# Second attention: mask matmuls of the shifted pass replaced by selects on GpSimd

## The chip, the cores and the metric

The kernel runs on one core of one Trainium2 chip, in one launch. The metric is the device time of the launch in microseconds (us). The kernel before took 920.73 us, the median of 3 runs (919.67 to 921.72). One further execution was profiled.

## The reference

A batch of 4 sequences of 256 tokens, width 256, goes through four residual blocks, each behind a layer norm: a causal attention of 16 heads, a mixture of experts, a causal attention of 32 heads of width 8 with 8 key/value heads, and the same mixture of experts again. The change is in the third block. What it computes, cut down:

```python
q = (x @ Wq).reshape(b, s, 32, 8).transpose(0, 2, 1, 3)      # k, v: 8 heads, each used by 4 query heads
q, k = _apply_rope(q, cos, sin), _apply_rope(k, cos, sin)
scores = einsum('bhqd,bhkd->bhqk', q, k) / sqrt(8)
scores = where(causal, scores, -finfo.max)
probs = softmax(scores)
out = einsum('bhqk,bhkd->bhqd', probs, v) ... @ Wo
# fourth block
logits = xf @ router_w.T; top_vals, top_idx = top_k(logits, 2); out = sum over experts of weight * (silu(x Wg) * (x Wu)) Wd
```

## The kernel before, in words

Everything is written with explicit semaphores: each engine (TensorE or PE, VectorE or DVE, ScalarE or ACT, GpSimd or POOL, and SyncE for DMAs) runs its own list of instructions strictly in the order written, and waits for counts of the others.

The second attention (`attend_b_tensor`, `attend_b_vector`, `attend_b_scalar`) works in 32 steps n = 8b + g: batch b of 4, group g of 8, each group four heads. For a group there are two passes over the scores:

- `scores_tensor` (lines 447 to 462) writes masked scores, queries on the partitions, into three PSUM banks, and VectorE takes their negated row maxima (L595, L599). This pass runs one batch ahead: while batch b is attended, the scores of batch b+1 are made, one group in most steps, two in the step g = 0, none in g = 7, and none in the whole of batch 3.
- `shifted_tensor` (lines 500 to 518) writes the scores again with the keys on the partitions, three banks of 512 columns: banks 0 and 1 hold keys 0 to 127 of two heads each against all 256 queries, bank 2 keys 128 to 255 of four heads against queries 128 to 255. Each bank begins with one matmul that adds the mask (a table with -1e30 above the diagonal, multiplied by an identity: L500, L511); then for each head a matmul that adds the negated maxima through a selector (L505, L516) and the product of keys and queries (L507, L518).

ScalarE takes the exponential of each bank into the tile PTR, double buffered by group (L650). `pv_tensor` (L536, L540) multiplies it by the values, with a column of ones that gives the denominators; VectorE copies the result out (L620), `out_t_tensor` transposes it (L553) and VectorE divides (L627, L630).

In step n, TensorE does in this order: the shifted pass of group n, (other work of the step), the scores of the next batch, the product with the values of group n-1, the transposes of group n-2. The other work, for b > 0, is the end of batch b-1: transposes of the whole output (g = 2), its projection (g = 3, L579), the transposes of the next layer norm (g = 4, L372), the router's logits (g = 5, L1121) and the ranks of the tokens among the experts' slots (g = 6, L1133). VectorE has the matching parts: the residual and the norm (from L587), the two largest logits, the slots (up to L1167). When the slots of a batch are known, GpSimd scatters its rows into the experts' slots: `scatter_gpsimd`, eight indirect DMAs, four of L1330 (`slots_in`) and four of L1333 (`row_of_slot`). Through the whole second attention that is all that GpSimd has to do.

Batch 3 has its own end: after step 32 `finish_tensor` does the last `out_t_tensor`, then waits for the first tile of slots (a DMA from `slots_in`, which waits for the scatters), transposes it (L1375) and begins the experts of the fourth block (L1388), a stretch in which TensorE works nearly without a gap.

Of the kernel before, what the change touches and what calls it, by code (L numbers as in the profile page):

```python
# [13 lines left out]
ALU = mybir.AluOpType  # L14
# [3 lines left out]
P = 128  # L18
# [74 lines left out]
def build_hybrid(nc, dr, out):  # L93

    ctx = ExitStack()
    with ctx:
# [3 lines left out]
        def sem(name):  # L100
            return ctx.enter_context(nc.semaphore(name))
# [156 lines left out]


        s_const = sem("s_const")  # L260
        s_x = [sem(f"s_x{b}") for b in range(B)]
        s_wa = sem("s_wa")
        s_wc = sem("s_wc")
        s_wb = sem("s_wb")
# [7 lines left out]
        def named(prefix, names):  # L272
            return {n: sem(f"{prefix}_{n}") for n in names.split()}
# [6 lines left out]

        AN = ("placed scores maxima lo max_t max_e shifted exps pv pv_e out_t "
              "divided all_t all_e projected added")
        AT = {0: named("at0", AN), 2: named("at2", AN + " values")}


        PA = named("pa", "item evac_s evac_v summed placed_k")
# [190 lines left out]
        def shifted_tensor(l, b, g):  # L477


            s = AT[l]  # L480
            G, q, k, v, hd, scale, wo = heads(l, b)
            bank, nT = banks(l, g, True), nTs[b % 2]
            if g == 0:
                nc.tensor.wait_ge(s["max_e"], b + 1)
            if g == 0 and b == 0 and l == 2:
                nc.tensor.wait_ge(PB["vall"], 1)
                nc.tensor.wait_ge(PB["prod"], B + 1)

            def free(i):

                if l == 2:
                    later(nc.tensor, s["exps"], max(3 * (b * G + g - 1) + i + 1, 0))
                elif i == 0 and g < 2:
                    nc.tensor.wait_ge(s["maxima"], (b + 1) * 3 * G)
                elif i == 0:
                    nc.tensor.wait_ge(s["exps"], b * 3 * G + 3 * (g - 1))

            for i in range(2):
                free(i)
                nc.tensor.matmul(bank[i][:, :].rearrange("p (n s) -> p n s", n=2)[:, :, 0:P], identb[:, :],  # L500
                                 masks[:, 1, None, 0:P].broadcast_to([P, 2, P]),
                                 start=True, stop=False, skip_group_check=True)
                for j in range(2):
                    h = 4 * g + 2 * i + j
                    nc.tensor.matmul(bank[i][:, j * S:(j + 1) * S], sel[:, h:h + 1].broadcast_to([PARTS * 32, P]),  # L505
                                     nT[:, :], start=False, stop=False, skip_group_check=True)
                    last = nc.tensor.matmul(bank[i][:, j * S:(j + 1) * S], k(h)[:, 0:P], q(h)[:, :],  # L507
                                            start=False, stop=j == 1, skip_group_check=True)
                last.then_inc(s["shifted"], 1)
            free(2)  # L510
            nc.tensor.matmul(bank[2][:, :].rearrange("p (n s) -> p n s", n=4), identb[:, :],  # L511
                             masks[:, 1, None, 0:P].broadcast_to([P, 4, P]),
                             start=True, stop=False, skip_group_check=True)
            for j in range(4):
                h = 4 * g + j
                nc.tensor.matmul(bank[2][:, j * P:(j + 1) * P], sel[:, h:h + 1].broadcast_to([PARTS * 32, P]),  # L516
                                 nT[:, P:S], start=False, stop=False, skip_group_check=True)
                last = nc.tensor.matmul(bank[2][:, j * P:(j + 1) * P], k(h)[:, P:S], q(h)[:, P:S],  # L518
                                        start=False, stop=j == 3, skip_group_check=True)
            last.then_inc(s["shifted"], 1)  # L520

        def pv_tensor(l, b, g):

            s = AT[l]
            G, q, k, v, hd, scale, wo = heads(l, b)
            va, n = values_of(l, b), g % 2
            nc.tensor.wait_ge(s["exps"], b * 3 * G + 3 * (g + 1))
            later(nc.tensor, s["pv_e"], b * G + g)
            if g == (2 if l else 0):
                later(nc.tensor, s["added"], b)  # L530
            if g == 0 and l == 0:
                nc.tensor.wait_ge(PA["evac_s"], (b + 1) * len(BY_S))
            elif g == 0:
                nc.tensor.wait_ge(s["values"], b + 1)
            for j in range(4):
                nc.tensor.matmul(BK[6][32 * j:32 * j + 32, 0:S], va[:, 0, v(4 * g + j), :],  # L536
                                 PT[:, n, j // 2, (j % 2) * S:(j % 2 + 1) * S],
                                 start=True, stop=False, skip_group_check=True, tile_position=(0, 32 * j))
            for j in range(4):
                last = nc.tensor.matmul(BK[6][32 * j:32 * j + 32, P:S], va[:, 1, v(4 * g + j), :],  # L540
                                        PT[:, n, 2, j * P:(j + 1) * P],
                                        start=False, stop=True, skip_group_check=True, tile_position=(0, 32 * j))
            last.then_inc(s["pv"], 1)
# [236 lines left out]
        def attend_b_vector():  # L780
            for g in range(GB):
                maxima_vector(2, 0, g)
            nc.vector.wait_ge(PB["stored0"], 16 * 3)
            nc.vector.wait_ge(PB["stored1"], 16 * (PARTS + 1))
            parts_vector(2, 0)
            for n in range(RUN + 1):
                b, g = n // GB, n % GB
                ahead = scores_in(n)
                if g == 0 and ahead:
                    maxima_vector(2, *ahead.pop(0))  # L790
                if g == 3 and b > 0:
                    add_vector(2, b - 1)
                    stats_vector(3, b - 1, (AT[2]["added"], b))
                if g == 4 and b > 0:
                    normed_vector(3, b - 1)
                for bb, gg in ahead:
                    maxima_vector(2, bb, gg)
                if g == GB - 1 and b < B - 1:
                    parts_vector(2, b + 1)
                if g == 5 and b > 0:  # L800
                    logits_vector(3, b - 1)
                if g == 6 and b > 0:
                    slots_vector(3, b - 1)
                if n >= 1:
                    pv_vector(2, (n - 1) // GB, (n - 1) % GB)
                if n >= 2:
                    divide_vector(2, (n - 2) // GB, (n - 2) % GB)
                if g == 5 and b > 0:
                    largest_vector(3, b - 1)
                if g == 6 and b == B - 1:  # L810
                    full_tiles_vector(3)

        def attend_b_scalar():
            max_scalar(2, 0)
# [802 lines left out]
        def _(sp):  # L1617
            xd = dr["x"].rearrange("(t p) d -> p t d", p=P)
            for t in range(0, NT, 2):
                sp.dma_start(xres[:, t:t + 2, :], xd[:, t:t + 2, :]).then_inc(s_x[t // 2], 16)  # L1620
            for dst, src in ((ident[:, :], "ident"), (identb[:, :].bitcast(U16), "identb"), (masks[:, :, :].bitcast(U16), "masks"),
                             (sel[:, :].bitcast(U16), "sel"), (rope[:, :, :], "rope_a")):
                sp.dma_start(dst, dr[src]).then_inc(s_const, 16)
# [53 lines left out]
        @block.gpsimd  # L1677
        def _(pool):
            pool.memset(zeros, 0.0).then_inc(s_init, 1)
            pool.memset(vaug[:, :], 1.0).then_inc(s_init, 1)  # L1680
            pool.memset(vaug2, 1.0).then_inc(s_init, 1)
            pool.memset(R1[0:32, 0:2 * HA * S], 0.0).then_inc(s_init, 1)
            pool.memset(room(EVEN, 2 * HA * S)[0:32, :], 0.0).then_inc(s_init, 1)
            pool.wait_ge(s_init, INIT)
            pool.wait_ge(s_wc, 16 * 6)
            pool.dma_start(xs_d.rearrange("(p n) d -> p (n d)", p=P).rearrange("p (c m) -> p c m", c=FILLS),
                           zeros[:, None, :].broadcast_to([P, FILLS, FILL])).then_inc(s_slots, 16)
            for b in range(B):
                project_a_gpsimd(b)
                if b == 1:  # L1690
                    number_unused(1)
                if b > 1:
                    scatter_gpsimd(1, b - 2)
            scatter_gpsimd(1, B - 2)
            experts_gpsimd(1)
            combine_gpsimd(1)
            pool.wait_ge(AT[0]["pv"], B * GA)
            pool.memset(vaug[:, 0:512], 1.0).then_inc(s_init, 1)
            project_b_gpsimd()
            for b in range(B - 1):  # L1700
                scatter_gpsimd(3, b)
            experts_gpsimd(3)
            combine_gpsimd(3)

        @block.vector
        def _(dve):
            norm_vector(0, lambda b: (s_x[b], 16))
            dve.wait_ge(LN[0]["transposed"], B)
            dve.memset(nparts[:, :, :, :], 0.0)
            dve.wait_ge(s_const, 16 * 5)  # L1710
# [136 lines left out]
```

## Time and profile before

| | |
|---|---|
| median of 3 runs | 920.73 us |
| profiled execution | 918.71 us, of which 916.5 us are the span |
| PE busy | 794.6 us (87% of the span) |
| DVE, ACT, POOL busy | 365.2, 290.3, 224.1 us |
| chain that ended last | PE 80%, DVE 8%, DMA 5% |
| second attention | from about 529 us to about 694 us of the span |

A row of a group of instructions names line, engine, operation, output<-input with shapes and count, then busy time and mean duration, then the idle time of the engine just before them and what ended it. A row of the timeline gives start, duration (of the whole run of instructions where the row ends in xN), engine, line and operation, and in brackets the idle time before it. Matmuls overlap in the pipeline: the distance from one start to the next is what one costs TensorE, not its duration.

### The profile page before, as it was taken

The page shows a single profiled execution, that of the slowest core. Times are in us where ns is not written, and L with a number is a line of the kernel's source. Part 1 is how long each engine was busy: PE and PEld are TensorE (multiplying, and loading weights), DVE is VectorE, ACT ScalarE, POOL GpSimd, SP SyncE. Part 2 cuts the span into 40 slices and gives each one's busy share as a digit, 9 for nine tenths or more (in the row PEclk, how much of TensorE's full clock was granted, in tenths as well). Part 3 has the DMA queues.
Part 4 walks back from the last instruction along what each step waited for, and adds up shares of the span by engine and source line. Part 5 has one row for each costly group of instructions (what it writes and reads, how often), then busy time and mean ns, then how long its engine had stood idle before and what let it go on. Part 6 is the DMA issues. An engine that isn't in the chain of part 4 may idle for free.

```text
span 916.5 us, 14815 instructions
## 1 busy us (share of the span) xinstructions
PE 794.6 (87%) x5020; PEld 604.0 (66%) x5021; DVE 365.2 (40%) x902; ACT 290.3 (32%) x527; POOL 224.1 (24%) x260
## 2 busy tenths in 40 slices
PE   1989799999989999999955389989897999999990
PEld 0767677777767677777744257767664767777760
DVE  8445154543633322222236476676543421221212
ACT  1101203114233343433313214445463234334321
POOL 8351004333131511211223400011302421211212
PEclk9999899999999999999986779999998999999995
DMA  6962913213963216100221631211311111001004
GB/s 185 415 144 83 330 78 86 65 39 94 353 201 90 64 35 232 40 24 33 63 69 41 196 80 34 52 43 41 128 39 57 58 35 34 29 29 34 29 18 143
DMA packets 48123, 88.09 MB, mean 96 GB/s; under 512 B 8913, under 2 KB 37329, under 8 KB 45937
## 3 DMA queue, kind: packets, MB, share of 16 engines
q1 hardware_dynamic: 36743, 54.56, 21.2%
q0 software_dynamic: 7568, 30.97, 9.2%
q10 hardware_dynamic: 3760, 1.87, 0.7%
q8 instruction: 33, 0.54, 0.3%
q14 instruction: 19, 0.16, 0.1%
HBM read 52.04 MB, written 35.03 MB: 95 GB/s over the span
## 4 chain that ended last, share of the span: by engine, by line
PE 80%; DVE 8%; DMA 5%; issue 2%; ACT 2%; POOL 1%; SPq 0%; ACTq 0%; POOLq 0%; DVEq 0%
PE bank L1388 24%; PE bank L1415 13%; PE bank L883 9%; PE bank L462 4%; PE bank L507 4%; PE bank L1401 4%; PE bank L518 2%; PE bank L452 2%; PE bank L536 2%; PE bank L505 2%; PE bank L579 2%; DVE stat L327 2%; DVE XN L599 1%; DMA PTR<-rows_out 1%; PE bank L553 1%
## 5 line engine op out<-in xcount | busy, mean ns | idle before, releaser
L1388 PE MATMUL bank<-wgu,R 128*128 x736 | 225.5, 459 | 0.5 <-ACT R L1423 0.4
L1388 PEld LDWEIGHTS bank<-wgu,R 128*128 128x128 f32 x736 | 137.8, 193 | 65.9 <-issue 3.7
L1415 PE MATMUL bank<-R 112*128 (+1 forms) x552 | 127.0, 379 | 1.2 <-ACT R L1437 1.2
L1415 PEld LDWEIGHTS bank<-R 112*128 112x128 f32 (+1 forms) x552 | 104.4, 190 | 22.3 <-issue 1.7
L1453 DVE TENSOR_TENSOR R<-R,bank 128x344 f32<-128x344 f32 x92 | 47.1, 512 | 180.4 <-PE bank L1388 169.8
L650 ACT ACTIVATE PTR<-bank 128x512 f32<-128x512 f32 x144 | 83.5, 597 | 98.8 <-PE bank L507 83.3
L1364 POOL DMA_INDIRECT rows_out<-R,XN x46 | 45.8, 996 | 169.4 <-ACT R L1445 157.8
L1460 DVE COPY R<-bank 112x512 f32<-112x512 f32 x46 | 31.7, 690 | 103.8 <-PE bank L1401 103.8
L599 DVE TENSOR_REDUCE XN<-bank 128x2 f32<-128x512 f32 x96 | 63.1, 684 | 11.0 <-PE bank L462 11.0
L1431 ACT ACTIVATE R<-bank 128x344 f32<-128x344 f32 x92 | 41.8, 457 | 76.8 <-PE bank L1388 76.6
L1445 ACT ACTIVATE R<-bank 128x256 f32<-128x256 f32 x46 | 17.7, 384 | 146.8 <-PE bank L1415 146.8
L1356 POOL DMA_DIRECT2D XN<-row_of_slot x46 | 26.3, 572 | 138.2 <-issue 135.5
L1330 POOL DMA_INDIRECT slots_in<-R,stat x16 | 15.5, 970 | 176.8 <-DVE stat L1167 173.2
L926 POOL TENSOR_TENSOR R<-wgu 128x256 f32<-128x256 f32 x32 | 23.2, 724 | 120.0 <-DVE wgu L898 120.0
L595 DVE TENSOR_REDUCE XN<-bank 128x4 f32<-128x512 f32 x48 | 33.1, 689 | 44.8 <-PE bank L452 44.7
L505 PE MATMUL bank<-XN,sel_sb 96*128 96x256 bf16 x192 | 49.6, 276 | 0.0
L1401 PE MATMUL bank<-ident_sb,R 128*112 128x128 f32 (+1 forms) x276 | 40.6, 274 | 4.5 <-issue 4.2
L883 PE MATMUL bank<-xnT,R 128*128 128x256 f32 (+2 forms) x176 | 42.4, 398 | 2.3 <-DVE wgu L898 1.5
L372 PE MATMUL bank<-ident_sb,XN 128*128 128x128 f32 x40 | 8.9, 368 | 38.7 <-DVE XN L352 38.7
L883 PE MATMUL bank<-wgu,R 96*128 96x256 f32 (+1 forms) x176 | 40.7, 384 | 0.8 <-issue 0.8
L1401 PEld LDWEIGHTS bank<-ident_sb,R 128*112 128x112 f32 (+1 forms) x276 | 32.3, 135 | 11.6 <-issue 4.6
L883 PEld LDWEIGHTS bank<-xnT,R 128*128 128x128 f32 (+2 forms) x176 | 32.1, 187 | 11.8 <-issue 5.8
(167 smaller groups left out, 1284.1 us busy)
## 6 DMA issues: line engine op xcount, KB each, us to landing
wgu<-in_wgu SPq DMA_DIRECT2D x10, 1376.0 KB, 11.3
slots_in<-PTR POOLq DMA_DIRECT2D x1, 9088.0 KB, 26.1
row_of_slot<-in_unused POOLq DMA_DIRECT2D x2, 4544.0 KB, 17.8
R<-slots_in SPq DMA_DIRECT2D x46, 128.0 KB, 2.0
wgu<-R SPq DMA_DIRECT2D x32, 128.0 KB, 2.4
R<-R SPq DMA_DIRECT2D x32, 128.0 KB, 2.4
PTR<-rows_out SPq DMA_DIRECT2D x16, 256.0 KB, 3.2
R<-in_wd SPq DMA_DIRECT2D x8, 448.0 KB, 6.0
```

Source lines behind the costliest of these rows:

```text
L462: last = nc.tensor.matmul(bank[1 + i][:, j * S:(j + 1) * S], q(h)[:, P:S], k(h)[:, :], start=False, stop=j == 1, skip_group_check=True)
L505: nc.tensor.matmul(bank[i][:, j * S:(j + 1) * S], sel[:, h:h + 1].broadcast_to([PARTS * 32, P]), nT[:, :], start=False, stop=False, skip_g ...
L507: last = nc.tensor.matmul(bank[i][:, j * S:(j + 1) * S], k(h)[:, 0:P], q(h)[:, :], start=False, stop=j == 1, skip_group_check=True)
L599: nc.vector.tensor_reduce(nmax[:, 1, 4 * g + 2 * i:4 * g + 2 * i + 2], bank[1 + i][:, :].rearrange("p (n s) -> p n s", n=2), AX, ALU.max, ...
L650: nc.scalar.activation(PT[:, g % 2, i, :], banks(l, g, True)[i][:, :], ACT.Exp, scale=scale).then_inc(s["exps"], 1)
L883: last = nc.tensor.matmul(dst, w, r, start=kk in (0, None), stop=kk in (1, None))
L1364: g.indirect_dma_start(y_d[:, :], bass.IndirectOffsetOnAxis(ap=rows[:, p:p + 1], axis=0), yo[:, p, :], None).then_inc(s[f"ys{p}"], 16)
L1388: last = nc.tensor.matmul(BK[2 * half + gu][:, 0:IH], xsT[:, p, kk, :], wgu[:, bass.ds(e * (KD * GU) + (kk * GU + gu * I + half * IH), IH) ...
L1401: last = nc.tensor.transpose(BK[4 + c // 4][0:CH[c], (c % 4) * P:(c % 4 + 1) * P], hh[:, CO[c]:CO[c] + CH[c]], ident[:, :])
L1415: last = nc.tensor.matmul(down_bank(i)[:, 0:D], hT[0:CH[c], p, c, :], wd[0:CH[c], bass.ds(e * (6 * D) + c * D, D)], start=c == 0, stop=c == 5)
L1431: a.activation(sg[:, half * IH:(half + 1) * IH], BK[2 * half][:, 0:IH], ACT.Silu).then_inc(s["silu"], 1)
L1453: v.tensor_tensor(hh[:, half * IH:(half + 1) * IH], sg[:, half * IH:(half + 1) * IH], BK[2 * half + 1][:, 0:IH], ALU.mult).then_inc(s["hid ...
```

## The change

The shifted pass of the second attention has no mask matmuls any more; the first attention keeps them. The scores above the diagonal therefore go unmasked through the exponential, and GpSimd then sets the exponentials above the diagonal to zero in place, with two `affine_select` instructions per group: one over the four diagonal blocks of banks 0 and 1 (128 partitions, 4 x 128 elements), once the second exponential of the group is done, one over bank 2 (128 x 512), once the third is done. The product with the values waits for the selects (semaphore `selected`) where it waited for the exponentials. On GpSimd a new `attend_b_gpsimd` issues the selects of group n in order of n and, behind those of g = 6 of a batch b > 0, the scatters of batch b-1. The scatters of batch 3 stay in `experts_gpsimd`. To have a semaphore free, the loads of the input x of batches 1 to 3 share one, and the first norm of batch 1 waits for all three.

```diff
-        s_x = [sem(f"s_x{b}") for b in range(B)]
+        s_x = [sem("s_x0"), sem("s_x123")]
...
+            masked = l == 0
+
             for i in range(2):
                 free(i)
-                nc.tensor.matmul(bank[i][:, :].rearrange("p (n s) -> p n s", n=2)[:, :, 0:P], identb[:, :],
-                                 masks[:, 1, None, 0:P].broadcast_to([P, 2, P]),
-                                 start=True, stop=False, skip_group_check=True)
+                if masked:
+                    nc.tensor.matmul(...same as before...)
                 for j in range(2):
                     h = 4 * g + 2 * i + j
                     nc.tensor.matmul(bank[i][:, j * S:(j + 1) * S], sel[:, h:h + 1].broadcast_to([PARTS * 32, P]),
-                                     nT[:, :], start=False, stop=False, skip_group_check=True)
+                                     nT[:, :], start=not masked and j == 0, stop=False, skip_group_check=True)
...
-            nc.tensor.wait_ge(s["exps"], b * 3 * G + 3 * (g + 1))
+            if l == 0:
+                nc.tensor.wait_ge(s["exps"], b * 3 * G + 3 * (g + 1))
+            else:
+                nc.tensor.wait_ge(s["selected"], 2 * (b * G + g + 1))
...
+        def select_gpsimd(n):
+
+            s = AT[2]
+            pt = PT[:, n % 2, :, :]
+            wide = pt[:, 0:2, :].rearrange("p b (j s) -> p (b j) s", j=2)[:, :, 0:P]
+            narrow = pt[:, 2, :].rearrange("p (j s) -> p j s", j=4)
+            for block, at in ((wide, 2), (narrow, 3)):
+                nc.gpsimd.wait_ge(s["exps"], 3 * n + at)
+                nc.gpsimd.affine_select(block, block, pattern=[[0, 4], [1, P]], compare_op=ALU.is_ge, fill=0.0,
+                                        base=0, channel_multiplier=-1).then_inc(s["selected"], 1)
+
+        def attend_b_gpsimd():
+            for n in range(RUN):
+                select_gpsimd(n)
+                b, g = n // GB, n % GB
+                if g == 6 and b > 0:
+                    scatter_gpsimd(3, b - 1)
...
-            for b in range(B - 1):
-                scatter_gpsimd(3, b)
+            attend_b_gpsimd()
...
-            norm_vector(0, lambda b: (s_x[b], 16))
+            norm_vector(0, lambda b: (s_x[0], 16) if b == 0 else (s_x[1], 16 * 3))
```

How the instructions stand on GpSimd, before, from the last work ahead of the second attention to the first two scatters:

```order
L1015 TENSOR_TENSOR PTR<-PTR 128x256
L1017 MEMSET R 32x5120 [waits pb_summed]
L1330 DMA slots_in<-R,stat 9088x256 [waits ff3_rows,ff3_consts,ff3_slot]
L1330 DMA slots_in<-R,stat 9088x256 x3
L1333 DMA row_of_slot<-wb,stat 9088x128 x4
L1330 DMA slots_in<-R,stat 9088x256 [waits ff3_slot]
```

Nothing stands between the scatters of two batches. After, on GpSimd around the first scatters (steps 14 and 15; `ff3_slot` is signalled by VectorE's L1167, which is L1192 in the changed file, and L828 is the select):

```order
L828 AFFINE_SELECT PTR<-PTR 128x4x128 [waits at2_exps]
L828 AFFINE_SELECT PTR<-PTR 128x512 [waits at2_exps]
L1355 DMA slots_in<-R,stat 9088x256 [waits ff3_rows,ff3_consts,ff3_slot]
L1355 DMA slots_in<-R,stat 9088x256 x3
L1358 DMA row_of_slot<-wb,stat 9088x128 x4
L828 AFFINE_SELECT PTR<-PTR 128x4x128 [waits at2_exps]
L828 AFFINE_SELECT PTR<-PTR 128x512 [waits at2_exps]
```

The selects of step 15 stand behind the eight scatters, and so do those of steps 23 and 31. On TensorE, before, the transposes of one step and the shifted pass of the next (the names: identb_sb the identity, XN the maxima, PTR the exponentials):

```order
L553 MATMUL bank<-ident_sb,XN 128x128 [waits at2_divided,at2_pv_e]
L553 MATMUL bank<-ident_sb,XN 128x128
L500 MATMUL bank<-masks_sb,identb_sb 128x2x128 [waits at2_exps]
L505 MATMUL bank<-XN,sel_sb 128x256
L507 MATMUL bank<-wgu 128x256
```

and the product with the values, which stands at the end of the step:

```order
L457 MATMUL bank<-masks_sb,identb_sb 128x2x128 [waits at2_maxima]
L462 MATMUL bank<-R 128x256 x2
L536 MATMUL bank<-PTR,vaug 32x256 [waits at2_pv_e,at2_exps]
L536 MATMUL bank<-PTR,vaug 32x256 x3
L540 MATMUL bank<-PTR,vaug 32x128 x4
```

After, on TensorE from the end of a step's scores into the next shifted pass:

```order
L543 MATMUL bank<-PTR,vaug 32x256 [waits at2_pv_e,at2_selected]
L543 MATMUL bank<-PTR,vaug 32x256 x3
L547 MATMUL bank<-PTR,vaug 32x128 x4
L560 MATMUL bank<-ident_sb,XN 128x128 [waits at2_pv_e]
L560 MATMUL bank<-ident_sb,XN 128x128
L508 MATMUL bank<-XN,sel_sb 128x256 [waits at2_exps]
L510 MATMUL bank<-wgu 128x256
```

The mask matmul at the head of each bank is gone, and the product with the values waits for `at2_selected`. The order on VectorE, ScalarE and SyncE is the same as before.

## Rows read from the trace of the kernel before

**Rows 1.** Groups of instructions, 545 to 690 us: line, engine, operation, count | busy, mean | idle
```profile
L650 ACT ACTIVATE PTR<-bank 128x512 f32<-128x512 f32 x96 | 55.4, 597 | 59.8 <-PE bank L507 57.1 <-PE bank L518 0.7
L500 PE MATMUL bank<-masks_sb,identb_sb 128*128 128x256 bf16 x64 | 17.8, 278 | 0.5 <-ACT XN L637 0.5
L511 PE MATMUL bank<-masks_sb,identb_sb 128*128 128x512 bf16 x32 | 12.5, 389 | 0.0
```
**Rows 2.** Timeline, one shifted pass: start, duration, engine, line, operation
```profile
602.65 0.27 PE L500 MATMUL bank<-masks_sb,identb_sb 128*128 128x256 bf16 x1
602.76 0.28 PE L505 MATMUL bank<-XN,sel_sb 96*128 96x256 bf16 x1
...
603.75 0.38 PE L511 MATMUL bank<-masks_sb,identb_sb 128*128 128x512 bf16 x1
...
603.97 0.22 PE L516 MATMUL bank<-XN,sel_sb 96*128 96x128 bf16 x1
```
**Rows 3.** Chain of work that ended last, batch 1: start, duration, what
```profile
594.49 0.70 DVE xres L587
...
599.93 0.63 PE bank L372 x4
```
**Rows 4.** Waits of PE, 535 to 700 us: total, times, longest
```profile
PE bank L372 <- DVE R L352: 2.9, 2, 1.5
...
PE bank L1133 <- DVE wb L1154: 0.7, 3, 0.2
```
**Rows 5.** Timeline of POOL, first and last of the eight scatters of a batch
```profile
613.97 0.99 POOL L1330 DMA_INDIRECT slots_in<-R,stat  x1 [93.78 <-DVE stat L1167]
...
622.92 0.96 POOL L1333 DMA_INDIRECT row_of_slot<-wb,stat  x1 [0.30 <-issue]
...
662.94 0.97 POOL L1333 DMA_INDIRECT row_of_slot<-wb,stat  x1 [0.30 <-issue]
684.51 0.97 POOL L1330 DMA_INDIRECT slots_in<-R,stat  x1 [20.61 <-DVE stat L1167]
...
693.42 0.96 POOL L1333 DMA_INDIRECT row_of_slot<-wb,stat  x1 [0.30 <-issue]
```
**Rows 6.** Timeline of PE, products of groups 15, 23, 31, and the experts' start
```profile
621.12 0.64 PE L536 MATMUL bank<-PTR,vaug 128*32 128x256 f32 x8
...
659.62 0.64 PE L536 MATMUL bank<-PTR,vaug 128*32 128x256 f32 x8
...
688.84 0.64 PE L536 MATMUL bank<-PTR,vaug 128*32 128x256 f32 x8 [1.19 <-DVE XN L620]
...
690.71 0.41 PE L553 MATMUL bank<-ident_sb,XN 128*128 128x128 f32 x2 [0.65 <-DVE XN L630]
...
694.61 0.66 PE L1375 MATMUL bank<-ident_sb,R 128*128 128x128 f32 x2 [3.49 <-DMA R<-slots_in]
```
**Rows 7.** Timeline of PE, its first work after a pause ahead of step 0
```profile
543.17 0.45 PE L473 MATMUL bank<-identb_sb,XN 128*96 128x128 bf16 x2 [2.36 <-DVE XN L613]
```
**Rows 8.** Stretches: busy PE, PEld, DVE, ACT, POOL, granted clock, DMA, GB/s
```profile
548.00:550.00 2.00, 2.00 (x19) 1.67 (x18) 0.30 (x1) 1.31 (x3) 0.00 (x0) 0.71 0.00 0
694.00:695.00 1.00, 0.39 (x2) 0.29 (x2) 0.00 (x0) 0.00 (x0) 0.38 (x1) 0.50 0.56 184
...
699.00:700.00 1.00, 1.00 (x4) 0.72 (x3) 0.00 (x0) 0.46 (x1) 0.00 (x0) 0.83 0.02 1
```
**Rows 9.** Groups of POOL's instructions over the span, same columns as rows 1
```profile
L1698 POOL MEMSET vaug<- 128x512 f32 x1 | 0.5, 529 | 0.0
L926 POOL TENSOR_TENSOR R<-wgu 128x256 f32<-128x256 f32 x32 | 23.2, 724 | 120.0 <-DVE wgu L898 120.0
```
**Rows 10.** Timeline, start of the kernel, GpSimd beside VectorE
```profile
4.58 6.91 POOL L1682 MEMSET R<- 32x8192 f32 x1
4.82 6.70 DVE L327 TENSOR_SCALAR stat<-stat 128x2 f32<-128x2 f32 x1
```
**Rows 11.** DMA issues, 0 to 20 us: count, KB each, median us to landing
```profile
xres<-in_x SPq DMA_DIRECT2D x4, 256.0 KB, 3.7
```

More of the change, by code:

```diff
@@ L282, in build_hybrid @@
               "divided all_t all_e projected added")
-        AT = {0: named("at0", AN), 2: named("at2", AN + " values")}
+        AT = {0: named("at0", AN), 2: named("at2", AN + " values selected")}
         PA = named("pa", "item evac_s evac_v summed placed_k")
@@ L496, in free @@
                     nc.tensor.wait_ge(s["exps"], b * 3 * G + 3 * (g - 1))
+            masked = l == 0
             for i in range(2):
                 free(i)
-                nc.tensor.matmul(bank[i][:, :].rearrange("p (n s) -> p n s", n=2)[:, :, 0:P], identb[:, :],
-                                 masks[:, 1, None, 0:P].broadcast_to([P, 2, P]),
-                                 start=True, stop=False, skip_group_check=True)
+                if masked:
+                    nc.tensor.matmul(bank[i][:, :].rearrange("p (n s) -> p n s", n=2)[:, :, 0:P], identb[:, :],
+                                     masks[:, 1, None, 0:P].broadcast_to([P, 2, P]),
+                                     start=True, stop=False, skip_group_check=True)
                 for j in range(2):
@@ L510, in shifted_tensor @@
             free(2)
-            nc.tensor.matmul(bank[2][:, :].rearrange("p (n s) -> p n s", n=4), identb[:, :],
-                             masks[:, 1, None, 0:P].broadcast_to([P, 4, P]),
-                             start=True, stop=False, skip_group_check=True)
+            if masked:
+                nc.tensor.matmul(bank[2][:, :].rearrange("p (n s) -> p n s", n=4), identb[:, :],
+                                 masks[:, 1, None, 0:P].broadcast_to([P, 4, P]),
+                                 start=True, stop=False, skip_group_check=True)
             for j in range(4):
@@ L516, in shifted_tensor @@
                 nc.tensor.matmul(bank[2][:, j * P:(j + 1) * P], sel[:, h:h + 1].broadcast_to([PARTS * 32, P]),
-                                 nT[:, P:S], start=False, stop=False, skip_group_check=True)
+                                 nT[:, P:S], start=not masked and j == 0, stop=False, skip_group_check=True)
                 last = nc.tensor.matmul(bank[2][:, j * P:(j + 1) * P], k(h)[:, P:S], q(h)[:, P:S],
@@ L1619, in _ @@
             for t in range(0, NT, 2):
-                sp.dma_start(xres[:, t:t + 2, :], xd[:, t:t + 2, :]).then_inc(s_x[t // 2], 16)
+                sp.dma_start(xres[:, t:t + 2, :], xd[:, t:t + 2, :]).then_inc(s_x[min(t // 2, 1)], 16)
             for dst, src in ((ident[:, :], "ident"), (identb[:, :].bitcast(U16), "identb"), (masks[:, :, :].bitcast(U16), "masks"),
```

## The prediction

> **What bounds the kernel now.** I read the page first: TensorE is busy for most of the span, and the chain that ended last runs on it. The second attention decides, so I read its groups of instructions next. ScalarE is idle ahead of its exponentials for 59.8 us of this stretch, nearly all of it ended by the matmul L507 of the shifted pass [rows 1]: the exponentials wait for TensorE, not the other way round. So shortening the shifted pass can pay. Then I read the chain through the stage, to find the steps in which something else ends last. In batches 1 to 3 there are three: from the end of the projection (g = 3) VectorE adds, norms and takes maxima from 594.49 us until TensorE starts the norm's transposes at 599.93 [rows 3], and TensorE waits for them [rows 4]; at g = 6 TensorE waits for the counts before the ranks [rows 4]; and then for the slots. Last I read GpSimd: it is free until the slots of a batch are known, and then issues eight scatters back to back, first start 613.97, last start 622.92, 0.30 us between two [rows 5]. One scatter thus takes (622.92 - 613.97) / 7 = 1.28 us of GpSimd, eight take 9.9 us.
>
> **The mask matmuls.** Removed are two L500 and one L511 in each of 32 steps: 64 and 32 instructions [rows 1]. Their durations (278 and 389 ns) overlap with the neighbours; what one costs is the distance to the next start: 602.76 - 602.65 = 0.11 us and 603.97 - 603.75 = 0.22 us [rows 2]. A step gets 2 x 0.11 + 0.22 = 0.44 us shorter, all 32 together 14.1 us. That is the ceiling. It counts only where TensorE ends last:
> - Steps 0 to 7: all eight. Step 0 runs at half the clock (the granted clock is back only within 548 to 550 us [rows 8]), so it saves 0.88 us.
> - Batches 1 to 3, g = 4: the chain on VectorE from the projection on is not shortened, so TensorE only waits 0.44 us longer for L352 [rows 4]. The same at g = 6, where it already waits up to 0.2 us for L1154 [rows 4] and the shifted pass stands right ahead. Nothing gained.
> - Steps 15, 16, 23, 24 and 31: swallowed by the stalls below.
> - What is left of batch 1 is 8, 9, 10, 11, 13; of batch 2, 17, 18, 19, 21; of batch 3, 25, 26, 27, 29.
>
> Together 7 + 5 + 4 + 4 = 20 steps of 0.44 us and one of 0.88: -9.7 us.
>
> **The price of a select.** No row shows one. From below: a memset of 128 x 512 took 0.529 us, one write per element; from above: a TENSOR_TENSOR of 128 x 256 took 0.724 us with two reads and a write, so 512 elements would take about 1.45 [rows 9]. A select reads once and writes once, between the two; I take 0.95 us, 1.9 us per group, and keep 0.53 and 1.45 as ends. The Trainium skill, "GPSIMD Engine Reference" (Elementwise, side-by-side cycle accounting), gives 769 ns as measured for 512 elements in a tight loop without branches; with that price each of the three stalls below would be about 0.4 us shorter and the sum about 1 us lower. No row here shows that price.
>
> In an ordinary step the selects are covered. In the steps without scores (the tightest), TensorE has between the end of the shifted pass n-1 and the product of group n-1 only the product before it (about 0.8 us), two transposes (0.37) and the shifted pass n, now 1.32: 2.5 us. The exponentials end about 0.9 us after the shifted pass, so with 0.95 us the second select ends near 2.0 to 2.4. With scores there is over 1 us more. From about 1.1 us per select that cover is gone.
>
> **The new wait: selects queued behind scatters.** The selects of groups 15, 23 and 31 stand behind the eight scatters, and the product with the values of these groups waits for them; everything later on TensorE is queued behind that product. The slots' signal does not come earlier relative to what precedes it.
> - Group 15: the scatters end at 622.92 + 0.96 = 623.88 [rows 5]; 0.30 to the next instruction, 1.90 for the selects, 0.10 to wake TensorE: 626.2. Before, the product started at 621.12 [rows 6]. +5.1 us.
> - Group 23: 662.94 + 0.97 + 2.30 = 666.2 against 659.62 [rows 5, 6]: +6.6 us. More than for group 15, since no scores are made in batch 3.
> - Group 31: 693.42 + 0.96 + 2.30 = 696.7. Before, the product was at 688.84 and the last transpose at 690.71, 1.87 us later, and TensorE then only waited for the slots' DMA until 694.61 [rows 6]. Now that DMA is there in time, and the product is late: 696.7 + 1.87, plus 0.8 and 0.5 for product and transposes at half the clock, gives L1375 at 699.9, 5.2 us later. Of that 1.1 us comes back, as below: +4.1 us.
>
> The clock. After a pause of 2.36 us TensorE resumed at 543.17 [rows 7], and the granted clock was back at full within 548 to 550 us; the mean of 0.71 there puts it at 549.2, 6.0 us after the resumption. After the pause that ended at 694.61 it was at 0.50, and by the mean of 0.83 in 699 to 700 back at 699.3, 4.7 us after [rows 6, 8]. These levels are 1.2 and 2.4 GHz. In the stalls of groups 15 and 23 TensorE would have nothing for some 6 and 7 us, at places where it runs at full clock today. So each is followed by 4.7 to 6 us at half the clock, which loses half of that, 2.4 to 3.0; I take 2.7 each, +5.4 us. For group 31 the pause exists already; TensorE is awake 3 us before L1375, so the dense work of L1388 meets the low clock for a shorter time, which is the 1.1 us above.
>
> **Two smaller terms.** A small VectorE instruction, TENSOR_SCALAR on 128 x 2 elements in SBUF, took 6.70 us beside a memset on GpSimd that ran from 4.58 for 6.91: it ended when the memset ended [rows 10]. So some VectorE work cannot run beside GpSimd's work on SBUF. The Trainium skill, "SBUF — State Buffer" (Who interferes with whom), calls it an exclusive lock on a port pair shared by the two, held for a whole instruction; by that rule, which the row agrees with, each select can hold up the norm, the largest logits and the slots. In this stage the selects fall mostly ahead of these chains (the exponentials are late in the same steps), so I take one third of a select in each of the three batches, +1.0 us, with ends 0 and 4. The wait for x: the four loads are issued by 2.9 us and land in 3.7 us [rows 11], so by about 6.6; VectorE's next work is held by the memset until 11.5 anyway [rows 10]. Nothing; without that cover it would cost up to 2 us once.
>
> **Sum.** -9.7 + 5.1 + 6.6 + 4.1 + 5.4 + 1.0 = +12.5 us. Against the profiled execution, 918.71, that is 931.2; the median of the runs is 2.0 above the profiled one, so the forecast is 933. The experts behind it are bound by TensorE and give nothing back.
>
> **The rivals.**
> - The scatters don't hold the selects (faster). If GpSimd starts the selects of groups 15, 23 and 31 beside the scatters' descriptor work, no product is late and the clock never falls. Then 25 or 26 of the 32 steps count, -11.4 + 1.0: about 910. It decides from the point where the selects end within 6.6 us of the slots' signal instead of 12. Against it: the eight scatters follow one another at 1.28 us, though nothing but GpSimd's order separates them [rows 5]. 8%.
> - The stalls are there but mild: selects near 0.53 us (3 x 2 x 0.42 = -2.5), and the clock holds through the pauses or returns sooner (-5.4). Then +3 to +6, about 922 to 927. For it: the pause ahead of 543.17 came behind looser work than the new pauses will. 15%.
> - GpSimd becomes a bound in every step: selects of 1.45 us, as two TENSOR_TENSOR of half the size. The stalls grow by 3 x 1.0; in the steps without scores the product waits some 0.85 us more (7, 25, 26, 27, 29: 4.3), and VectorE is held 3 us more. +10.3 on the forecast: about 943. For it: a select has to work out an index for each element, which neither end of my bounds does. 17%.
> - The forecast, with its own range 927 to 940: 60%.
>
> The range 925 to 944 holds the forecast's case, most of the mild one and half of the heavy one. Measurement tells 0.2%, 1.8 us, from no change. Faster by more than that: 8%. Within: the lowest corner of the mild case, 5%. Slower: 87%.
>
> **What would show it.** In the profile after: no L500 or L511 in the second attention, 0.44 us less from shifted pass to shifted pass in batch 0; selects of about 0.95 us each; the selects of groups 15, 23 and 31 starting 0.3 us behind the last scatter; TensorE with three waits for GpSimd, some 6, 7 and 7 us long, and a granted clock of 0.50 behind the first two for about 5 us. The forecast is wrong if TensorE never waits for a select, if the selects take under 0.5 or over 1.4 us, or if the clock stays at full through the pauses.

## The result and the profile after

The changed kernel took 930.78 us, the median of 4 runs (925.23 to 934.86), against 920.2 us of the kernel before beside it: the ratio on record is 1.0135, with a 95% interval of 1.0104 to 1.0167, so 12 us slower. The medians by themselves lie 10.6 us apart (1.0115), inside that interval; differences from the changed kernel below start from 1.0135 and would be about 2 us smaller from the medians. The profiled execution took 930.94 us, its span is 929.2. The four runs spread over 9.6 us, those of before over 2.2. The fastest has the highest mean granted clock and the slowest the lowest: 0.947 at 925.2, 0.935 and 0.933 at 930.9 and 930.6, 0.930 at 934.9.

The groups of the second attention, which answer to [rows 1] (columns as there):

```profile
L657 ACT ACTIVATE PTR<-bank 128x512 f32<-128x512 f32 x95 | 50.9, 598 | 60.9 <-PE bank L510 60.4 <-PE bank L522 0.5
L828 POOL TENSOR_SCALAR_AFFINE_SELECT PTR<-PTR 128x512 f32<-128x512 f32 x64 | 39.6, 640 | 107.7 <-ACT PTR L657 107.7
```

L500 and L511 are gone from this stretch; there are 64 selects of 640 ns in the mean. What TensorE waited for between 535 and 715 us (total, times, longest), against [rows 4]:

```profile
PE bank L543 <- POOL PTR L828: 18.5, 3, 8.5
PE bank L372 <- DVE R L352: 4.7, 3, 2.2
PE bank L1158 <- DVE wb L1179: 3.3, 3, 1.1
```

Three waits for a select, 18.5 us in all, that did not exist. The wait for the norm's L352 grew from 2.9 to 4.7 us, the one for the counts (L1133 before, L1158 now) from 0.7 to 3.3. The timeline of GpSimd around the first scatters, which answers to [rows 5]:

```profile
601.56 1.22 POOL L828 TENSOR_SCALAR_AFFINE_SELECT PTR<-PTR 128x512 f32<-128x512 f32 x2 [3.90 <-ACT PTR L657]
605.98 0.99 POOL L1355 DMA_INDIRECT slots_in<-R,stat  x1 [3.20 <-DVE stat L1192]
...
614.91 0.97 POOL L1358 DMA_INDIRECT row_of_slot<-wb,stat  x1 [0.30 <-issue]
615.90 2.39 POOL L828 TENSOR_SCALAR_AFFINE_SELECT PTR<-PTR 128x512 f32<-128x512 f32 x4
```

The selects of group 15 start 0.02 us behind the last of eight scatters, and those of group 16 follow at once, four in 2.39 us. TensorE's products of groups 15, 23 and 31, and the start of the experts, against [rows 6]:

```profile
617.17 1.08 PE L543 MATMUL bank<-PTR,vaug 128*32 128x256 f32 x8 [4.86 <-POOL PTR L828]
...
664.25 1.08 PE L543 MATMUL bank<-PTR,vaug 128*32 128x256 f32 x8 [5.19 <-POOL PTR L828]
...
702.88 1.08 PE L543 MATMUL bank<-PTR,vaug 128*32 128x256 f32 x8 [8.49 <-POOL PTR L828]
...
706.11 0.63 PE L1400 MATMUL bank<-ident_sb,R 128*128 128x128 f32 x2
```

Each product lasts 1.08 us instead of 0.64: it runs at the low clock. L1400, which in [rows 6] ended a wait of 3.49 us for the slots' DMA, now starts with no wait for it. The stretches, against [rows 8] (busy PE, PEld, DVE, ACT, POOL, granted clock):

```profile
614.00:616.00 2.00, 0.00 (x0) 0.00 (x0) 0.00 (x0) 0.00 (x0) 1.68 (x3) 0.61 0.15 49
616.00:618.00 2.00, 0.83 (x8) 0.40 (x12) 0.00 (x0) 0.00 (x0) 2.00 (x4) 0.50 0.10 33
618.00:620.00 2.00, 2.00 (x19) 1.27 (x12) 0.85 (x3) 0.31 (x1) 0.29 (x1) 0.50 0.04 8
620.00:622.00 2.00, 2.00 (x19) 1.63 (x18) 0.00 (x0) 1.51 (x3) 0.29 (x1) 0.68 0.00 0
...
710.00:712.00 2.00, 2.00 (x5) 1.29 (x4) 0.00 (x0) 0.46 (x1) 0.00 (x0) 0.50 0.02 7
712.00:714.00 2.00, 2.00 (x8) 1.32 (x8) 0.51 (x1) 0.22 (x1) 0.00 (x0) 0.64 0.00 0
```

Behind the first stall the clock is back at about 621.3, 4.1 us after TensorE resumed, behind the second at 672.5, 8.2 us after; at the start of the experts only at about 713.4, 10.5 us after the product of group 31.

### The profile page after: what moved, and what is told of

It is laid out like the page before. It is cut to its first block, busy times and chain, and to the rows that moved or that the text cites. A ratio compares the mean times of both kernels' runs of the same rounds, so it can differ in the third digit from the quotient of the medians.

```text
span 929.2 us, 14688 instructions
## 1 busy us (share of the span) xinstructions
PE 791.2 (85%) x4924; PEld 599.7 (65%) x4925; DVE 368.6 (40%) x902; ACT 286.4 (31%) x527; POOL 263.5 (28%) x324
## 4 chain that ended last, share of the span: by engine, by line
PE 77%; DVE 8%; DMA 5%; POOL 4%; issue 3%; ACT 2%; SPq 1%; ACTq 0%; POOLq 0%; DVEq 0%
PE bank L1413 23%; PE bank L1440 13%; PE bank L908 9%; PE bank L510 4%; PE bank L462 4%; PE bank L1426 3%; PE bank L522 2%; PE bank L452 2%; PE bank L543 2%; PE bank L508 2%; POOL slots_in L1355 2%; DMA PTR<-rows_out 2%; DVE stat L327 2%; PE bank L560 1%; DVE XN L606 1%
## 5 line engine op out<-in xcount | busy, mean ns | idle before, releaser
L657 ACT ACTIVATE PTR<-bank 128x512 f32<-128x512 f32 x144 | 79.6, 597 | 101.1 <-PE bank L510 87.8
L828 POOL TENSOR_SCALAR_AFFINE_SELECT PTR<-PTR 128x512 f32<-128x512 f32 x64 | 39.6, 640 | 107.7 <-ACT PTR L657 107.7
L508 PE MATMUL bank<-XN,sel_sb 96*128 96x256 bf16 x192 | 51.6, 291 | 0.5 <-ACT XN L644 0.5
L543 PE MATMUL bank<-PTR,vaug 128*32 128x256 f32 x320 | 28.2, 427 | 19.7 <-POOL PTR L828 18.5
L627 DVE COPY XN<-bank 128x256 f32<-128x256 f32 x48 | 20.2, 420 | 61.7 <-PE bank L547 61.2
```

The source lines that it names most:

```text
L657: nc.scalar.activation(PT[:, g % 2, i, :], banks(l, g, True)[i][:, :], ACT.Exp, scale=scale).then_inc(s["exps"], 1)
L828: nc.gpsimd.affine_select(block, block, pattern=[[0, 4], [1, P]], compare_op=ALU.is_ge, fill=0.0, base=0, channel_multiplier=-1).then_inc( ...
```

## The experiments

Every run stands beside runs of the kernel before on its own chip; differences in us are the ratio's distance from 1, on 920. The expectations are written on 920 us for the kernel before, which took 917.28 beside runs 1 to 4: 907.17, 908.08 and 908.06 there answer to 909.4, 910.2 and 909.9. Three explanations of the loss are told apart: S, the selects stand behind the scatters, with the low clock after those stalls; L, the selects hold up VectorE; C, the shorter shifted pass by itself lets the granted clock fall.

**1. Masks removed, no selects**

```diff
             for n in range(RUN):
-                select_gpsimd(n)
                 b, g = n // GB, n % GB
...
-                nc.tensor.wait_ge(s["selected"], 2 * (b * G + g + 1))
+                nc.tensor.wait_ge(s["exps"], b * 3 * G + 3 * (g + 1))
```

> The changed kernel without the selects, the product with the values waiting for the exponentials as before; the scatters stand alone on GpSimd. It leaves out the zeroing of the exponentials above the diagonal. What remains is the removal of the mask matmuls. Theory S (the loss is the selects queued behind the scatters, and the low clock after those stalls): 25 steps of 0.44 us and step 0 twice, about 11.5 us under the 920 of before, 908 to 910. Rival L (the loss is VectorE held by selects): the same here. Rival C (a shorter shifted pass lets TensorE pause more and the granted clock falls for that alone): half of the gain is lost, 913 to 916, with stretches at a granted clock of 0.50 in the second attention that the kernel before does not have.

907.17 against 917.28 us, ratio 0.9885 (0.9856 to 0.9915): 10.6 us faster, for a kernel that leaves out the zeroing. From the end of step 0's pause to the start of the experts no stretch of this run before 681 us, once step 0 is over, has a granted clock under 1. The kernel before has none there either. So the shorter passes alone neither lose the gain nor lower the clock: C falls in its simple form. S and L stand.

**2. Masks put back, selects and their wait kept**

```diff
-            masked = l == 0
+            masked = True
```

> The changed kernel with the mask matmuls put back into the shifted pass of the second attention; selects, their wait and the order of the scatters as changed. Only the new wait and the new work are left. Theory S: the three stalls of 4 to 7 us stay, each up to 1 us shorter, and the clock falls after them: 920 + 4 + 6 + 4 + 5 + 1, 936 to 940. L: the same size, but without waits of TensorE for GpSimd above 3 us. C: without the looser passes the clock falls only after the stalls, and the time is at the low end, 933 to 936.

939.68 us, ratio 1.024 (1.022 to 1.026): 22 us slower than before. The changed kernel is 12 us slower, so the masks are worth 10 us beside the stalls too, the same within the intervals as without them. TensorE waited for the selects three times, up to 8 us, nearly as long as in the changed kernel (18.5 us in all), which is against L.

```profile
PE bank L543 <- POOL PTR L828: 17.5, 3, 8.0
```

**3. The scatters spread between the selects**

```diff
+            pending = iter(())
             for n in range(RUN):
                 select_gpsimd(n)
                 b, g = n // GB, n % GB
                 if g == 6 and b > 0:
-                    scatter_gpsimd(3, b - 1)
+                    pending = scatters_gpsimd(3, b - 1)
+                    for _ in range(4 if b == B - 1 else 2):
+                        next(pending)
+                else:
+                    next(pending, None)
+            for _ in pending:
+                pass
```

`scatters_gpsimd` issues the same eight DMAs and stops behind each until the next is asked for.

> The changed kernel with the eight scatters of a batch spread: for batches 0 and 1 two behind the selects of step g = 6 and one behind those of each later step; for batch 2 the four of slots_in, then the selects of group 31, then the four of row_of_slot. Nothing else is different. Theory S: no stall behind scatters, so the gain of the masks is there less 1 to 4 us for VectorE held by selects: 909 to 914, no wait of TensorE for a select above 1 us. L: the stalls go but time stays near 918 to 922, since each step's VectorE chain is held. C: 914 to 918, with low clock in the steps g = 4 to 6.

908.08 against 917.28 us, ratio 0.9894 (0.9874 to 0.9915): 9.8 us faster than before, and some 22 us faster than the changed kernel, with the same instructions on every engine. A second time, on another chip: 909.8 against 917.07, ratio 0.9928 (0.9905 to 0.9952). S is confirmed. Its timeline of GpSimd shows the selects of groups 15 and 16 with scatters between them:

```profile
607.24 0.99 POOL L1366 DMA_INDIRECT slots_in<-R,stat  x1 [3.20 <-DVE stat L1199]
608.54 0.97 POOL L1366 DMA_INDIRECT slots_in<-R,stat  x1 [0.31 <-issue]
609.52 1.23 POOL L828 TENSOR_SCALAR_AFFINE_SELECT PTR<-PTR 128x512 f32<-128x512 f32 x2
610.91 0.98 POOL L1366 DMA_INDIRECT slots_in<-R,stat  x1 [0.17 <-issue]
612.79 1.21 POOL L828 TENSOR_SCALAR_AFFINE_SELECT PTR<-PTR 128x512 f32<-128x512 f32 x2 [0.89 <-ACT PTR L657]
```

The second select group now waits 0.89 us for its exponentials, and TensorE waits for no select of groups 0 to 30. One wait of 3.4 us is left, for group 31, behind the four scatters of slots_in; I had expected none above 1 us and had forgotten these four. It costs little, since the slots' DMA takes about as long: from product 29 to the experts' transpose it is 10.7 us here and 10.0 in run 1.

**4. Selects that nobody waits for**

```diff
-            pt = PT[:, n % 2, :, :]
-            wide = pt[:, 0:2, :].rearrange("p b (j s) -> p (b j) s", j=2)[:, :, 0:P]
-            narrow = pt[:, 2, :].rearrange("p (j s) -> p j s", j=4)
+            wide = narrow = vaug[:, 512:1024].rearrange("p (j s) -> p j s", j=4)
             for block, at in ((wide, 2), (narrow, 3)):
                 nc.gpsimd.wait_ge(s["exps"], 3 * n + at)
+                later(nc.gpsimd, s["selected"], 2 * n + at - 2)
...
-                nc.tensor.wait_ge(s["selected"], 2 * (b * G + g + 1))
+                nc.tensor.wait_ge(s["exps"], b * 3 * G + 3 * (g + 1))
```

> The changed kernel with the selects working in place on 512 unused columns of another tile, and the product with the values waiting for the exponentials; nobody waits for the selects, but they are as many and as long, and the scatters stand behind them. It leaves out the zeroing above the diagonal. Against the run without selects this prices what the selects do to VectorE and to the scatters alone. S: 1 to 4 us over the run without selects, 910 to 913. L: 8 us or more over it, 917 or more, with VectorE instructions on SBUF that last 0.3 to 0.6 us longer beside a select.

908.06 us beside 907.17 without selects, on the same chip; ratio 0.989 (0.9863 to 0.9917) to before. The selects by themselves cost 0.9 us, within what these runs can tell: L, which asked for 8 us or more, falls. Since both selects here work on the same columns, each waits for the one before, and a pair takes 1.40 us instead of 1.22, so they are priced a little high. But the mechanism is there. TensorE's waits between 530 and 720 us with these selects

```profile
PE bank L372 <- DVE R L352: 4.8, 3, 2.2
PE bank L1154 <- DVE wb L1175: 3.3, 3, 1.1
```

and in run 1, without any:

```profile
PE bank L372 <- DVE R L352: 4.1, 3, 1.9
...
PE bank L1154 <- DVE wb L1175: 2.0, 3, 0.7
```

So 0.7 + 1.3 = 2.0 us of waits come from the selects, in three batches. The rest of the growth since the kernel before (2.9 to 4.1 and 0.7 to 2.0) stands in run 1 too, where TensorE only arrives earlier. And run 4 has a stretch at half the clock that run 1 doesn't have, in the step of the norm of batch 1:

```profile
631.00:632.00 1.00, 1.00 (x12) 0.83 (x11) 0.13 (x1) 0.57 (x1) 0.23 (x1) 0.97 0.00 0
632.00:633.00 1.00, 1.00 (x9) 0.49 (x10) 1.00 (x2) 0.02 (x1) 0.00 (x0) 0.50 0.00 0
```

**5 and 6. One kind of stall at a time**

Run 5 spreads the scatters of batches 0 and 1 only, run 6 those of batch 2 only (edits against the code of experiment 3):

```diff
-                    for _ in range(4 if b == B - 1 else 2):
+                    for _ in range(8 if b == B - 1 else 2):
...
-                    for _ in range(4 if b == B - 1 else 2):
+                    for _ in range(4 if b == B - 1 else 8):
```

> As the run with the scatters spread, but for batch 2 all eight scatters stand ahead of the selects of group 31, as in the changed kernel. It keeps the third stall and takes away the first two. Theory S: over the spread run (908) comes the third stall with the low clock at the experts' start, 4 to 7 us: 912 to 915. If the third stall were hidden by the DMA for the first slots, 908 to 909.

> The changed kernel with only the third stall taken away: for batch 2 the four scatters of slots_in, the selects of group 31, then the four of row_of_slot; batches 0 and 1 as in the changed kernel. S: the changed kernel's 931 less the third stall, 924 to 927; with the run that spreads only the first two this adds up to the spread run.

Run 5: 914.75 against 919.39 us, ratio 0.995 (0.9925 to 0.9976). Run 6: 925.08, ratio 1.0064 (1.0037 to 1.0091). From the changed kernel's 1.0135, taking away the first two stalls is worth 0.0185, 17 us; taking away the third 0.0071, 6.5 us; both together by experiment 3 0.0241, 22 us. The two single steps add up to 23.5, the same within the intervals.

**7. TensorE kept busy through the stalls**

```diff
+            if l == 2 and b * G + g in (15, 23, 31):
+                nc.tensor.wait_ge(s["pv_e"], b * G + g)
+                for _ in range({15: 38, 23: 44, 31: 70}[b * G + g]):
+                    nc.tensor.matmul(BK[6][:, 0:2 * P], identb[:, :], masks[:, 0, :], start=True, stop=True,
+                                     skip_group_check=True)
```

> The changed kernel with extra matmuls (128 x 256, bf16, into the bank of the product with the values, which the product then overwrites) ahead of the product of groups 15, 23 and 31: 38, 44 and 70 of them, 4.2, 4.8 and 7.7 us at 0.11 us each, so that TensorE is busy while it would have waited for the select. The waits stay as long. If the low clock is a cost of its own, as S has it: the granted clock stays at full through the stalls, and 5 to 8 us are saved, 922 to 926. If the clock costs nothing that is not hidden elsewhere: 930 to 932.

924.21 us, ratio 1.0066 (1.0038 to 1.0093): 6.3 us faster than the changed kernel (the two intervals together leave about 2 to 10), with 152 matmuls more. The stalls are as long as before, only filled:

```profile
616.00:618.00 2.00, 2.00 (x21) 1.79 (x20) 0.00 (x0) 0.00 (x0) 1.69 (x3) 1.00 0.20 64
618.00:620.00 2.00, 1.30 (x21) 0.65 (x19) 0.01 (x1) 0.00 (x0) 2.00 (x4) 1.00 0.10 33
```

The granted clock stays at 1.00 through them, and the experts start at full clock at 701.6; a short stretch at 0.50 ahead of the third, 687.8 to 691.3, ended before its extra matmuls began at 691.73. So of the stalls' cost, some 6 us are the low clock behind them, not the waiting.

**8. Spread scatters, and extra matmuls at group 31**

```diff
+            if l == 2 and b * G + g == 31:
+                nc.tensor.wait_ge(s["pv_e"], b * G + g)
+                for _ in range(30):
+                    nc.tensor.matmul(BK[6][:, 0:2 * P], identb[:, :], masks[:, 0, :], start=True, stop=True,
+                                     skip_group_check=True)
```

> The run with the scatters spread, plus 30 extra matmuls of 0.11 us ahead of the product of group 31, where TensorE waited 3.4 us for the select. If the low clock at the start of the experts comes from that pause: the granted clock stays higher there and 2 to 4 us are saved against the spread run beside it, 904 to 906. If the clock falls there anyway, because TensorE is loose for some 10 us around the end of the attention: the same as the spread run, 907 to 909.

> The run with the scatters spread once more, beside the one with the extra matmuls: 907 to 909.

909.61 us, ratio 0.9919 (0.9896 to 0.9942), beside 909.8 and 0.9928 of the spread kernel: no difference. Both stated cases are hit halfway: the time is that of the second, but the stretch at 0.50 at the experts' start did get shorter in the profiles (687.5 to 690.9 us, against 679.6 to 686.4). The runs of the spread kernel scattered from 904.98 to 913.67 here. What sets the clock there is not settled.

## Why the prediction was right, and where its terms were off

The forecast was +12.5 us, the ratio says +12, the medians +10.6. The mechanism is confirmed: experiment 3 takes away nothing but the order in which scatters and selects stand, and the loss turns into a gain. Term by term, by the distances between products with the values in the two profiles (before, after). Product n is that of group n and stands in step n + 1. The first matmul ahead of step 0 is at 543.17 [rows 7] before, at 540.14 after, 3.0 us earlier; in the eleven profiles kept here, whose kernels differ ahead of it in the loads of x at most, it stands anywhere from 540.14 to 544.39. So distances are compared and not times.

| term | forecast | measured |
|---|---|---|
| masks, steps 0 and 1 | -0.88 - 0.44 = -1.32 | 9.96 to 9.09: -0.87 |
| masks, steps 2 to 11 | -4.4 | 42.35 to 37.93: -4.42 |
| masks, steps 13, 19 and 29 | -1.32 | -1.33 |
| masks, steps 17, 18, 21, 25, 26 and 27 | -2.64 | -2.64 (taken as forecast, and added back below) |
| stall of group 15, from product 13 on | +5.1 | 9.49 to 13.54: +4.05 |
| stall of group 23, from product 21 on | +6.6 | 7.93 to 13.00: +5.1 |
| group 31: product 29 to the experts' transpose | +5.2 | 11.49 to 15.82: +4.3 |
| group 31, clock in the experts' start (rest of the span) | -1.1 | 221.9 to 223.1: +1.2 |
| low clock behind groups 15 and 23 | +5.4 | 1.9 and 3.9: +5.8 |
| VectorE held by selects (products 10 to 11, 12 to 13, 18 to 19, 28 to 29) | +1.0 | +1.6 |
| low clock in batch 2, ahead of its stall (products 19 to 21) | 0 | 10.15 to 12.66, and 0.44: +2.95 |
| sum | +12.5 | +15.7 |

The clock's 1.9 is product 15 to 17 (8.50 to 9.54) with the masks' 0.88 added back; the 3.9 is product 23 to 26 (12.01 to 14.55) with 1.32 added back. The span grew by 12.7 us: these 15.7, less the 3.0 by which this execution was ahead before step 0.

**Step 0 counted twice** did not come out: steps 0 and 1 together saved 0.87 us, where 1.32 were forecast. The shifted pass of step 0 did get 0.85 us shorter (3.41 to 2.56), but the clock came back 6.0 us after the resumption in both profiles (549.2 and 546.2). What was removed from the slow stretch let other work move into it.

**The select's price** was mis-sized: 0.64 us, not 0.95, and a pair took 1.22, not 1.90. The 769 ns of the Trainium skill, "GPSIMD Engine Reference" (Elementwise, side-by-side cycle accounting), were nearer than my midpoint; the lower end, the memset of 0.529 [rows 9], was nearer still. And the gap of 0.30 us that I took from scatter to scatter [rows 5] doesn't exist from a scatter to a select. The gap there is 0.02, and TensorE started 0.05 us after the second select of group 15 (617.12 to 617.17), where I had 0.10. Together 0.28 + 0.68 + 0.05 = 1.0 us per stall; groups 15, 23 and 31 came out 1.05, 1.5 and 0.9 us short. The waits themselves were 4.86, 5.19 and 8.49 us, where the prediction named some 6, 7 and 7.

**VectorE held by selects** was too small, and the step that failed is "the selects fall mostly ahead of these chains". They fell on two instructions of them; in batch 1:

```profile
590.72 1.05 DVE L352 TENSOR_SCALAR R<-xres,stat 128x256 f32<-128x256 f32 x2
...
601.59 0.62 DVE L1179 TENSOR_TENSOR wb<-wb 128x16 bf16<-128x16 f32 x1
```

In the kernel before the first pair took 0.73 and the second 0.18 us. The first stands beside a pair of selects that took 1.44 instead of 1.22 us, the second started 0.03 us behind a select (601.56, above) and ended with it. That is the port pair of [rows 10] again, and the rule in the Trainium skill, "SBUF — State Buffer" (Who interferes with whom), fits: whoever comes first holds it. The steps with these chains came out 0.31, 0.45, 0.41 and 0.44 us longer where I had put 0 (products 10 to 11, 12 to 13, 18 to 19, 28 to 29). Runs 1 and 4 put the whole at 2.0 us of waits, with 0.44 for products 20 to 21 as the fifth place.

**The clock in batch 2** was no term of the sum. Products 19 to 21 took 12.66 us, in two stretches at half the clock, around 638 to 642 and 648 to 656:

```profile
638.00:639.00 1.00, 1.00 (x10) 0.46 (x11) 1.00 (x2) 0.09 (x1) 0.00 (x0) 0.67 0.00 0
639.00:640.00 1.00, 1.00 (x16) 0.39 (x8) 0.82 (x2) 0.00 (x0) 0.00 (x0) 0.50 0.00 0
```

No stall stands ahead of the first of them, only the wait of 2.21 us for L352. The same place falls to 0.50 in runs 3 and 4 (631 to 636 us), and not in run 1 or the kernel before, which have no selects there. From product 18 to 21 it is 15.82 us in run 1, 16.58 in the second profile of the spread kernel, whose clock stays up there, 18.1 in each of runs 3 to 8, and 19.18 in the changed kernel. So with the selects come 0.76 us of held VectorE and, in most profiles, some 1.5 us of low clock right behind it; the last 1.0 us, with the second stretch, stands in the changed kernel's profile alone, and its cause is open. By time alone all of it is small: run 4 costs 0.9 us more than run 1.

**The clock behind group 31** had the wrong sign. I let the low clock end 4.7 to 6 us after TensorE resumed; it took 10.5, to 713.4, which is 7.3 us after L1400 started. Before, it was 4.7 us after L1375. So nothing came back.

**What held.** The ceiling and the places of the masks' gain (10.6 us in run 1, against 11.4 for it in the forecast's rival), the cover of the selects in ordinary steps, and that the loads of x cost nothing: VectorE's next norm started at 6.68 us instead of 4.89 and ended with the same memset, at 11.6 instead of 11.5. The rival with the scatters beside the selects fell; so did the heavy one, with selects at 0.64 us. The stalls' terms were too large by 3.4 us in all; the others were too small by 6.7: the clock in batch 2 2.95, the experts' start 2.3, VectorE 0.6, step 0 0.45, the clock behind the stalls 0.4. They cancelled in part only, and the rest of the agreement in the profile is the earlier start. That the size came out right is partly luck, that it is positive is not: run 2 alone shows 22 us of cost against 10 of gain.

## What to carry to other kernels

Before work is moved to an idle engine, look at what else stands in that engine's queue and when it becomes due: GpSimd was idle for 107.7 us ahead of its selects even in the changed kernel, and still eight DMA issues of 1.28 us each, right ahead of work that TensorE waits for, cost more than the whole change brings. The cure was to leave the instructions as they are and issue the DMAs spread between the selects, one or two at a time in the first two batches, four in the third: 10 us faster than before instead of 12 slower. And a stall of an engine at full clock is to be priced with the slow stretch behind it; here that was about a quarter of what the stalls cost (6.3 of 22 us, both with wide intervals).

## What the runs showed of the hardware

- Two `affine_select` of 128 x 512 f32 in place took 0.64 us each, 1.22 us as a pair. Of the two of group 0 in the changed kernel the strided block (4 x 128 of 256, at 545.13) took as long as the dense one (at 545.98), 0.64 us.
- An indirect DMA issue is followed by another after 0.30 us, by a select at once (615.88 to 615.90).
- The granted clock came back 4.1, 6.0, 8.2 and 10.5 us after a resumption in four places of the same execution. The changed kernel's four runs spread over 9.6 us and the four of before over 2.2, the fastest with the highest mean clock; beside the other experiments the runs of before spread over up to 6.5.
- Extra matmuls with no use made the kernel 6.3 us faster (about 2 to 10), by holding the clock at full through three pauses.
